# A graph layer on one Trainium2 core: x rows of the aggregation gathered to the place of its result, half of them during the messages; statistics early and counting work late in edge steps

### What does this kernel compute?

```python
h = jnp.maximum(_layernorm(x, axis=-1), 0.0)
seg = dst * r + edge_type
sums = jax.ops.segment_sum(h[src], seg, num_segments=n * r)
cnt = jax.ops.segment_sum(jnp.ones_like(src), seg, num_segments=n * r)
mean = (sums / jnp.maximum(cnt, 1.0)[:, None]).reshape(n, r, fin)
out = jnp.einsum('nri,rio->no', mean, W) + h @ W_root + bias
return x + jax.nn.relu(out)
```

### What was edited?

Five parts, all in one diff:

- **Place of the x rows.** The x rows of aggregation block b are gathered straight to their place in `orow`, and `finish` works there in place. `place(b)` is (b + 72) mod 100: blocks 0 to 27 lie above all early arrays, blocks 28 to 45 under `lanes` and `tiles1`, which are free after the sort, blocks 46 to 99 under the rest, W among it. So 46 of the 100 gathers go out before the aggregation: two in each of the message steps 7 to 17, 24 right behind the last message step's gathers. The other 54 follow with the aggregation steps, four to a step, behind the last product with W.
- **Message gathers.** With no x rows in it, `gs` holds the messages of 7 aggregation steps (`ASLOTS` 7), not 4.
- **Order on DVE in edge steps.** Two of the statistics pairs go together (in the first job of an aggregation step, in the fourth of a message step), and none into the last job; the counting task moves from the fourth to the fifth job.
- **Sort.** DVE builds the lanes of every eighth chunk of five blocks, not of every fourth: 15 of the 25 instructions L662 go to POOL.
- **Types of the tiles.** One comparison of 1 x 756 and its sum become the same with the tiles across partitions (128 x 7), turned by a transpose on PE and copied out in the next step.

A second bias tile `bias_agg` is loaded too (two more DMAs, one memset), but as `SEEDED_EDGES` is empty no edge job reads it.

```diff
-ASLOTS, ATILES = 4, 4
+ASLOTS, ATILES = 7, 4
+AHEAD0, AHEAD = 7, 2
+SEEDED_EDGES = ()
-GTILES = 34
-AGG_X = (18, 22, 26, 0)
-AGG_M = (4, 8, 12, 30)
+GTILES = MSLOTS * MTILES
+AGG_M = (0, 4, 8, 12, 16, 20, 24)
...
-        orow = sb("orow", [P, pl.FULL, F])
+        orow = sb("orow", [P, BLOCKS, F])
+        ROW = 4 * F
+        START = cdiv(taken[0], 2 * ROW) * 2
+        assert START < BLOCKS and BLOCKS % 2 == 0
+        free_after_sort = BLOCKS - START + under_sort // ROW
+
+        def place(b):
+            return (b + START) % BLOCKS
...
         def lanes_on_dve(c):
-            return c % 4 == 3
+            return c % 8 == 7
...
         def edge_x(st, q):
-            return gs[:, st.gx + 2 * q:st.gx + 2 * q + 2, :]
+            if st.kind == MSG:
+                return gs[:, st.gx + 2 * q:st.gx + 2 * q + 2, :]
+            b = place(st.nth * ATILES + 2 * q)
+            return orow[:, b:b + 2, :]
...
+            def gather_block(b):
+                G.indirect_dma_start(
+                    out=orow[:, place(b), :], out_offset=None, in_=x[:, :],
+                    in_offset=bass.IndirectOffsetOnAxis(ap=gidx[:, TILES + b:TILES + b + 1], axis=0)
+                ).then_inc(a_in[b // ATILES], 16)
...
                 gather_x(st)
-            pool.wait_ge(s_turned, 3)
-            for t, under in enumerate(((3,), (4,), (), (0,))):
-                for u, count in stores_in(under):
-                    pool.wait_ge(m_out[u], count)
-                pool.sem_inc(fetches, 1)
-                gather_x(pl.step(AGG0 + t))
-            for u, count in stores_in((1, 2)):
-                pool.wait_ge(m_out[u], count)
+                if st.nth == AHEAD0 - 1:
+                    pool.wait_ge(s_turned, 3)
+                    pool.sem_inc(fetches, 1)
+                if st.nth >= AHEAD0:
+                    for b in range(AHEAD * (st.nth - AHEAD0), AHEAD * (st.nth + 1 - AHEAD0)):
+                        gather_block(b)
+            for b in range(AHEAD * (MSTEPS - AHEAD0), free_after_sort):
+                gather_block(b)
+            fetched = free_after_sort
+            for u in range(MSLOTS):
+                pool.wait_ge(m_out[u], 16 * sum(1 for i in range(MSTEPS) if i % MSLOTS == u))
             pool.sem_inc(fetches, 1)
             for t in range(ASLOTS):
                 gather_m(pl.step(AGG0 + t))
-            for s in range(AGG0, ROOT0 - ASLOTS):
-                pool.wait_ge(fin_e, last_edge(pl.step(s)))
-                pool.sem_inc(fetches, 1)
-                gather_x(pl.step(s + ASLOTS))
-                gather_m(pl.step(s + ASLOTS))
-
             pool.wait_ge(s_need, 1)
+            pool.wait_ge(s_weights, 1)
+            pool.wait_ge(fin_e, last_edge(pl.step(BRIDGE0 - 1)))
+            pool.sem_inc(fetches, 1)
+            for s in range(AGG0, ROOT0):
+                if s >= AGG0 + 1 and s - 1 + ASLOTS < ROOT0:
+                    pool.wait_ge(fin_e, last_edge(pl.step(s - 1)))
+                    pool.sem_inc(fetches, 1)
+                    gather_m(pl.step(s - 1 + ASLOTS))
+                for b in range(fetched, min(fetched + ATILES, BLOCKS)):
+                    gather_block(b)
+                fetched = min(fetched + ATILES, BLOCKS)
...
             def types_of_tiles():
-                qb = iota_f[0:1, 0:TILES].rearrange("a (r q) -> a r q", r=1).broadcast_to([1, R - 1, TILES])
-                eb = total[0:1, 3, 0:R - 1].rearrange("a (r q) -> a r q", q=1).broadcast_to([1, R - 1, TILES])
-                link(V.tensor_tensor(begun[:, :, :], qb, eb, ALU.is_ge))
-                link(V.tensor_reduce(tile_type[:, :], begun[:, :, :].rearrange("a r q -> a q r"), AX_X, ALU.add))
+                dve.wait_ge(s_line, 1)
+                link(V.tensor_copy(line_f[:, :], line_i[:, :]))
+                link(V.tensor_scalar(begun[:, :], total[:, 3, 0:R - 1], line_f[:, 0:1], None, ALU.is_le))
+                to_pe(V.tensor_reduce(tile_col[:, :], begun[:, :], AX_X, ALU.add))
 
             def pack_types():
+                from_pe()
+                link(V.tensor_copy(tile_type[:, :], psP[0:1, 0:TILES]))
...
-                    n = min(2, pl.FULL - j.tile)
-                    V.scalar_tensor_tensor(out=orow[:, j.tile:j.tile + n, :], in0=psO[v][:, 0:n, :], scalar=0.0,
-                                           in1=edge_x(st, j.pair)[:, 0:n, :], op0=ALU.max, op1=ALU.add).then_inc(fin_e, 1)
+                    rows2 = edge_x(st, j.pair)
+                    V.scalar_tensor_tensor(out=rows2, in0=psO[v][:, :, :], scalar=0.0, in1=rows2,
+                                           op0=ALU.max, op1=ALU.add).then_inc(fin_e, 1)
...
-                    pieces = list(all_pairs(far))
+                    pieces = iter(all_pairs(far))
                     for i, j in enumerate(st.jobs):
+                        last = i == len(st.jobs) - 1
                         split(pl.job(j.n + 1))
                         if i == 1 and after_edges:
                             scales(nxt)
                         if j.dense or st.kind == MSG:
                             finish(j)
-                        if i < len(pieces):
-                            bn(far, pieces[i:i + 1] if i < len(st.jobs) - 1 else pieces[i:])
+                        if not last:
+                            many = 2 if i == (0 if st.kind == AGG else 3) else 1
+                            bn(far, [q for _, q in zip(range(many), pieces)])
                         if j.dense and st.kind == AGG:
                             finish(pl.job(j.n - 1))
                         if i == 2 and nxt.kind == AGG:
                             select(nxt)
-                        if i == 3 and st.kind == MSG and st.nth in msg_tasks:
+                        if last and st.kind == MSG and st.nth in msg_tasks:
                             msg_tasks[st.nth]()
```

More of the change, by code:

```diff
@@ L265, in build @@
         g_in = [sem(f"g_in{u}") for u in range(MSLOTS)]
-        a_in = [sem(f"a_in{u}") for u in range(ASLOTS)]
+        a_in = [sem(f"a_in{t}") for t in range(ASTEPS)]
         m_in = [sem(f"m_in{u}") for u in range(ASLOTS)]
@@ L311, in edge_x @@
         def edge_x(st, q):
-            return gs[:, st.gx + 2 * q:st.gx + 2 * q + 2, :]
-        def stores_in(slots):
-            return [(u, 16 * sum(1 for i in range(MSTEPS) if i % MSLOTS == u)) for u in slots]
+            if st.kind == MSG:
+                return gs[:, st.gx + 2 * q:st.gx + 2 * q + 2, :]
+            b = place(st.nth * ATILES + 2 * q)
+            return orow[:, b:b + 2, :]
         @block.sync
@@ L488, in norm @@
                     t = 2 * j.pair + c
-                    rows1 = xr[st.xslot][:, t, :] if j.dense else gs[:, st.gx + t, :]
+                    rows1 = xr[st.xslot][:, t, :] if j.dense else edge_x(st, j.pair)[:, c, :]
                     t += 0 if j.dense else DENSE
@@ L1023, in _ @@
                         turn_rows(rowpf[:, 0, :], rowpf[:, 1, :], rows[:, :])
+                    if i == 0 and st.s == LINK0 + 2:
+                        turn_types()
                     if i == 2 and st.kind == MSG:
```

53 lines of the change are left out of this document (37 added, 16 removed).

### Where does the old version spend its time?

How to read it: one execution, slowest core, us unless ns; L and a number is a source line. 1 busy time by engine, 2 the same in 40 slices (tenths; PEclk the granted TensorE clock), 3 DMA queues, 4 the chain that set the end, 5 groups by cost and what they waited for, 6 DMA issues and landing times.

```text
span 745.1 us, 15868 instructions
## 1 busy us (share of the span) xinstructions
PE 687.2 (92%) x5020; PEld 643.4 (86%) x5020; DVE 644.4 (86%) x1393; ACT 585.9 (79%) x1257; POOL 444.2 (60%) x503
## 2 busy tenths in 40 slices
PE   4899998999899899998999999999999999999990
PEld 3699997899888788998899999999898999999990
DVE  6999999688888888769888888988888889999980
ACT  4566678788778678889888888888887889999980
POOL 1197437465555554446477777777777777666521
PEclk9999999999999999999999999999999999999995
DMA  6954468777776767878677777777777679999841
GB/s 214 317 183 145 167 233 301 251 227 253 237 232 209 235 196 202 269 249 304 215 240 226 230 241 229 232 243 226 226 243 233 228 241 348 345 353 347 322 164 57
DMA packets 68614, 179.11 MB, mean 240 GB/s; under 512 B 10461, under 2 KB 27256, under 8 KB 68534
## 3 DMA queue, kind: packets, MB, share of 16 engines
q1 hardware_dynamic: 48582, 125.53, 48.5%
q0 software_dynamic: 19536, 51.79, 23.1%
q10 hardware_dynamic: 416, 0.79, 0.3%
HBM read 101.08 MB, written 78.56 MB: 241 GB/s over the span
## 4 chain that ended last, share of the span: by engine, by line
PE 44%; DVE 33%; ACT 13%; issue 7%; DMA 1%; SPq 0%; POOL 0%; ACTq 0%; POOLq 0%; DVEq 0%
PE psO L986 22%; PE psO L970 11%; PE psT L947 9%; DVE raw L572 9%; DVE hT_b L801 6%; DVE xr L809 5%; ACT h L491 5%; ACT hT_a L499 4%; DVE tiles L663 4%; DVE smat L793 3%; ACT gs L510 3%; PE psO L975 1%; PE psO L999 1%; DVE nmean L582 1%; DVE lanes L662 1%
## 5 line engine op out<-in xcount | busy, mean ns | idle before, releaser
L421 POOL DMA_INDIRECT gs<-in_x_dram,gidx x208 | 203.6, 979 | 152.0 <-issue 68.1
L491 ACT ACTIVATE h<-xr,nmean,rstd 128x256 f32<-128x256 f32 x392 | 212.2, 590 | 35.7 <-DVE nmean L582 35.5
L947 PE MATMUL psT<-ident,h 128*128 128x128 f32 x1200 | 182.5, 275 | 11.3 <-ACT h L491 10.9
L986 PE MATMUL psO<-wr_a,hT_a 128*128 128x256 f32 x912 | 173.1, 312 | 9.7 <-ACT hT_a L499 9.7
L801 DVE TENSOR_TENSOR hT_b<-psT,hT_a 128x512 fp32r<-128x512 f32 x228 | 156.1, 685 | 27.5 <-ACT hT_a L499 27.0
L947 PEld LDWEIGHTS psT<-ident,h 128*128 128x128 f32 x1200 | 145.7, 142 | 28.3 <-issue 10.4
L986 PE MATMUL psO<-wr_a,hT_b 128*128 128x256 f32 x912 | 147.8, 284 | 8.8 <-DVE hT_b L801 8.8
L809 DVE SCALAR_TENSOR_TENSOR xr<-psO,xr 128x512 f32<-128x512 f32 x196 | 134.1, 684 | 14.3 <-PE psO L986 13.7
L986 PE MATMUL psO<-wr_b,hT_a 128*128 128x256 f32 x912 | 146.1, 283 | 0.0
L986 PEld LDWEIGHTS psO<-wr_a,hT_a 128*128 128x128 f32 x912 | 129.6, 190 | 15.2 <-ACT hT_a L499 11.8
L499 ACT ACTIVATE hT_a<-psT 128x512 fp32r<-128x512 f32 x228 | 131.7, 578 | 5.7 <-PE psT L947 5.2
(11 more groups left out here) (162 smaller groups left out, 598.9 us busy)
## 6 DMA issues: line engine op xcount, KB each, us to landing
out_dram<-xr SPq DMA_DIRECT2D x98, 512.0 KB, 3.3
xr<-in_x_dram SPq DMA_DIRECT2D x97, 512.0 KB, 5.7
msgs<-gs SPq DMA_DIRECT2D x18, 768.0 KB, 4.5
smat<-dsts SPq DMA_DIRECT2D x25, 256.0 KB, 4.7
gs<-in_x_dram,gidx POOLq DMA_INDIRECT x208, 4.2
w_sb<-in_L_gnn_W_dram SPq DMA_DIRECT2D x2, 1024.0 KB, 11.5
gs<-msgs,midx POOLq DMA_INDIRECT x100, 4.4
out_dram<-orow,oidx POOLq DMA_INDIRECT x99
```

The costliest lines, as they stand in the source:

```text
L421: G.indirect_dma_start(out=gs[:, st.gx + k, :], out_offset=None, in_=x[:, :], in_offset=bass.IndirectOffsetOnAxis(ap=gidx[:, c:c + 1], axi ...
L491: ins = A.activation(h[j.n % 2][:, c, :], rows1, ACT.Relu, scale=rstd[u][:, t:t + 1], bias=nmean[u][:, t:t + 1])
L947: ins = nc.tensor.transpose(psT[j.n % 2][:, t * KC + k, :], h[j.n % 2][:, t, k * P:(k + 1) * P], ident[:, :])
L986: ins = MM(psO[v][:, t, :], left[u][:, t * KC + k, :], right[:, k, :], start=False, stop=(not j.agg and i == len(terms) - 1 and t == 1 and ...
```

### How fast was the old version?

| | |
|---|---|
| median of 3 runs | 746.66 us (746.56 to 748.47) |
| the profiled execution: its own time | 746.92 us |
| its span in the trace | 745.1 us |
| mean granted clock of TensorE in it | 0.983 |
| busy: PE, DVE, ACT, POOL | 92%, 86%, 79%, 60% |
| DMA | 179.11 MB, mean 240 GB/s |

### Did it help?

The kernel now needs 2.9% less time.

The changed kernel takes 725.69 us (median of 4 runs, 723.8 to 725.98), the kernel before beside it on the same chip 746.61 (746.29 to 748.47): ratio 0.971, 95% interval 0.9687 to 0.9733. The forecast was 722.0 us, range 716 to 731. The profiled execution of the changed kernel took 725.88 us, its span is 724.1.

A forecast was written before the change was run, and what follows sets the result against it. PE bounds the aggregation, busy 240.6 of 247 us, its waits traced to DVE's late statistics. Terms 12.2 (aggregation) + 9.7 (messages) + 1.5 (sort) + 1.6 (types) - 0.1 = 24.9 off 746.92 give 722.0 us, range 716 to 731.

The forecast's parts named there:

- The forecast's case: Whole kernel: the summed gains of 24.9 us give 722.0 us; 77%, alone spanning 716 to 727.
- Aggregation, -12.2: Aggregation steps: the late statistics pair moves to the first job, PE gains 0.53 us in each of 23 steps.
- POOL would stand without work after its fourteenth step: Aggregation: sign that POOL, issuing eight gathers a step for 14 steps, then has stretches without work.
- what is next late: Aggregation, DVE: two pairs ahead of the second job's split make 0.6 us more there; 9.6 holds DVE's work.
- Messages, -9.7: Message steps: 6.8 us from seven long tasks, 1.2 from three short ones, 1.7 from the weights task.
- 0.97 + 1.7: Message step 11, weights task: 0.97 us as a long task, plus 1.7 lost beyond its length, expected gone with a shorter wait.
- Gathers added there: Messages: 22 x-row gathers of 1.25 us, 2.5 a step, are covered by POOL's idle of 59.4 us.
- Sort, -1.5: Sort: three of five lane chunks leave DVE, PE gains 0.5 us from each; bounds 0 and 3.
- Types, -1.6: Types of the tiles, DVE: 2.45 us replaced by small instructions of 0.8 in all; bounds 0 and 2.4.
- Start, +0.1: Second bias tile: its memset adds 0.1 us to DVE; its two DMAs stand in SP's queue.
- POOL at 10.0: Rival, aggregation: DVE or POOL holds the step at 10.0 us, gain 3.2 in place of 12.2, 731.0 us; 7%.
- the last rival: Slower: PE waits for the split behind two pairs, 15.3 us in aggregation, 5.5 in messages, 767.7 us; 3%.

The follow-up runs named there:

- order_alone: The kernel before with only DVE's new order in edge steps; gathers, gs, sort and types as before: 734.58 us, ratio 0.9818.
- three_pairs: The changed kernel with three statistics pairs, not two, in the first job of an aggregation step: 728.18 us, ratio 0.974.
- no_order: The changed kernel with DVE's old order in edge steps (statistics pair in the last job, counting task in the fourth): 742.43 us, ratio 0.995.
- after_again: The changed kernel itself, unaltered, measured once more in a later group: 724.27 us, ratio 0.9713 to the kernel before.
- no_bias_agg: The changed kernel without the second bias tile, its two DMAs and its memset: 725.05 us, ratio 0.9706.
- lanes_back: The changed kernel with lanes on DVE for every fourth chunk again, not every eighth: 726.55 us, ratio 0.973.
- best: The changed kernel with counting tasks in the fourth job and divided over more steps, the last two in step 16, no second bias tile: 718.95 us.

### Why the prediction came out as it did

The forecast's case held: the time lies in the range, and the aggregation step fell to 9.60 us. The sum was 24.9 us where the two profiled executions are 21.0 apart, and the 3.9 us too much are mostly two terms, the start and the messages. Term by term:

- **Aggregation, -12.2: measured -11.7.** Right, and by the mechanism given: the square root has no wait left, the step is 9.60. That POOL would be next at 10.0 is shown by order_alone, which reaches it once its lead is used up. That POOL would stand without work after its fourteenth step was too much: it was still catching up, and its one wait is 1.9 us at 519.00. Its first scatter is then issued at 523.99. The prediction's "what is next late" named the split of the second job, with over a microsecond of room. The room is there (458.37 to 459.99 before, 453.86 to 455.79 after, 1.39 us even in three_pairs), but it is not what comes next: the scales behind that split, and the carry behind them, have about 0.5 us left, and the prediction had no such path.
- **Messages, -9.7: measured -7.8.** Two terms were mis-sized. The seven long tasks gained 0.82 us each, not 0.97 (steps of 12.58, 11.67, 12.10 and 11.67 became 11.76, 10.85, 11.28 and 10.84). The prediction's own rooms, 2.05 and 2.91 - 1.87 = 1.04, differ by 1.01 and not by 0.97. With the task of 2.91 us, the room is 2.91 - (11.28 - 10.23) = 1.86 us, not the 2.05 read from a step without a task in the earlier trace rows. Most of the other 0.19 stands in the rows of this step: the third product starts 0.74 us behind the start of the split, where 0.69 was taken, and the transposes behind it start 0.58 us after it (242.69 to 243.27) where a step without a task has 0.48 (296.09 to 296.57), so PE's stop costs 0.10 more than its length. That makes 5.8 in place of 6.8. And of the 1.2 us above clean in the three short steps, I booked all to DVE's tasks. Two of them did not change at all, 10.58 and 10.57 before and 10.58 twice after, because what is longer there is PE's own work:

```profile
158.85 0.25 PE L961 MATMUL psP<-ident,rowg 100*128 100x100 f32 x1
...
159.11 0.25 PE L961 MATMUL psP<-ident,rowd 100*128 100x100 f32 x1
...
211.20 0.51 PE L971 MATMUL psP<-ident,link_col 100*8 100x100 f32 x4
```

  The first group of four takes 0.35 us of PE's time (158.85 to 159.20, when the next transpose of rows starts), the second 0.34 (211.20 to 211.54). Only the third short step gained, 0.4. The step of the weights went from 14.15 to 11.68, 2.47 less, what the prediction had with 0.97 + 1.7 but for 0.2. That came out by luck, and not for the reason given: in no_order PE waits 1.99 us at that place, where it waited 1.81 before, and the granted clock behind it is 1.00, not 0.59, so the length of the wait does not decide it. That step takes 12.67 us there: the order wins 0.99 of the 2.47, and the other 1.48 is a fall of the clock in the one profiled execution of before.

```profile
271.00:274.00 3.00, 3.00 (x24) 2.82 (x23) 2.65 (x5) 2.87 (x7) 1.90 (x2) 1.00 0.67 255
```

- **Gathers added there.** Their cover held: POOL's idle at the message gathers fell from 59.4 us to 16.0, in 3 waits, and BRIDGE is unchanged to 0.01 us.
- **Sort, -1.5: measured -1.4.** Right.
- **Types, -1.6: measured -1.8 in LINK**, -2.0 in their own step and +0.3 in the next, where the transposed row is waited for. Right; the sum of the four new instructions, 0.8, was 0.78.
- **Start, +0.1: measured +2.0.** The largest miss. The memset takes 0.48 us, five times what I gave it; it writes one partition only, but 512 elements of it (a memset of 16 columns is 0.07 in the earlier trace rows):

```profile
32.80 0.48 DVE L869 MEMSET bias_agg<- 1x512 f32 x1 [0.16 <-DVE rowpad L684]
```

  The rest is not shown to be the change's: the last store of PRE is at 41.04, 40.49 and 41.12 us in executions of the changed kernel, after_again and no_bias_agg, which has no such tile, 40.65 in order_alone, which has none of the change's early parts, and 39.01 in the one execution before that the sum was made against. That one execution started early, and a sum against it inherits this.
- **The rivals.** No rival came about in the changed kernel. One was real one edit away: POOL at 10.0 (order_alone). A third statistics pair costs 2.9 us (three_pairs), but by the scales and the carry, not by the split that the last rival named. What I had not seen at all is that the last job is the worse place for the task, worth 2.6 us.

### What carries over to other kernels?

When several engines are nearly full, ask of each wait on the bounding engine which instruction made it late, and put what has a waiting reader ahead of what has none; then look for the next limit, here a queue that can issue one gather in 1.25 us, and move its work into a stretch in which it idles, because neither edit alone gives what both give. When an instruction moves ahead of another, follow everything that stands behind it in the queue, over the other engines back to the one that bounds: the reader that was named had 1.4 us left when another one cost time. Before the extra time of a step is booked to a wait, subtract what the bounding engine does more in that step by itself. A long instruction is placed by the room in front of each reader, and room read from a step without it was too large here; split it or try the neighbouring places. Do not book a fall of the clock in one execution as a gain of the change.

### What did the runs show of the hardware that was not expected?

**The same kernel, the same waits, two clocks.** At the start of the messages PE waits twice for hT_b, 1.7 to 1.8 us each, in both profiled executions of the changed kernel. In the first the granted clock from 130 to 134 us was then 0.57 of full speed, a mixture of the two levels of 1.2 and 2.4 GHz, in after_again it stayed at 1.00. The changed kernel, PE:

```profile
129.55 0.74 PE L1042 MATMUL psO<-wr_a,hT_b 128*128 128x256 f32 x4 [1.76 <-DVE hT_b L845]
130.63 1.09 PE L1003 MATMUL psT<-ident,h 128*128 128x128 f32 x4 [0.34 <-issue]
131.51 3.02 PE L1026 MATMUL psO<-w_sb,hT 128*128 x8
```

and after_again:

```profile
128.94 0.74 PE L1042 MATMUL psO<-wr_a,hT_b 128*128 128x256 f32 x4 [1.78 <-DVE hT_b L845]
130.04 0.63 PE L1003 MATMUL psT<-ident,h 128*128 128x128 f32 x4 [0.35 <-issue]
130.50 1.89 PE L1026 MATMUL psO<-w_sb,hT 128*128 x8
```

The first message step takes 10.13 us in the one and 8.62 in the other, 1.5 us of a kernel whose five executions in after_again spread over 2.0. The clock is not all of that spread: of those five the one with the lowest mean granted clock, 0.987, was the fastest (723.61 us), and one with 0.991 took 723.76. The step took 8.60 to 8.64 in no_order, no_bias_agg, lanes_back and best, and 10.09 to 10.31 in the other six, 10.28 before. What decides between them is not settled: PE's two waits are 1.72 to 1.78 us in both profiled executions of the changed kernel and in no_order, best and order_alone, and the first message step is short in three of these and long in two. A difference of about 1.5 us between two kernels in single profiles must therefore be looked for here first.

**Gathers beside a scan.** The gather that POOL issued during the scan on DVE took 2.22 us (timeline of the message step above) where its neighbours take 0.95, as the one of the earlier trace rows had taken 2.56; it ends at 242.67, 0.76 us behind the scan. The four long scans show that this is a wait and not a slower gather: the gathers issued during them took 2.67, 2.85, 2.87 and 2.22 us after, 2.78, 1.94, 2.72 and 2.56 before, and all eight end 0.75 or 0.76 us behind the end of their scan. The Trainium skill (SBUF — State Buffer, "Who interferes with whom") says that a DVE instruction with two SBUF inputs contends with a GpSimd instruction that reads SBUF; the scan has two, the gather reads its indices, and the trace agrees. It cost nothing here, as POOL had time in the messages.
